# New step sequences for the four compute engines, a new dealing of the PSUM banks and new dummy counts in a chained graph network kernel on eight cores

### What does this kernel compute?

```python
h = maximum(layernorm(x), 0)                       # layer 0: SAGE
agg = (adj @ h) / maximum(adj.sum(-1), 1e-6)
x = x + relu(concat([h, agg]) @ W.T)
h = maximum(layernorm(x), 0)                       # layer 1: attention weights over nodes
q, k = split(h @ W_qk.T); v = h @ W_v.T
w = softmax(((q @ k.T) / 8 * adj).sum(-1), axis=nodes)
x = x + w * v
h = maximum(layernorm(x), 0)                       # layer 2: three graph convolutions
h1 = relu(adj @ (h @ W1) + b1)
h2 = relu(adj @ (h1 @ W2) + b2)
x = x + adj @ (h2 @ W3) + b3
h = maximum(layernorm(x), 0)                       # layer 3: attention diffusion, three hops
Xw = h @ Wv + bv
e = leaky_relu(Xw @ aw[:d] (by column) + Xw @ aw[d:] (by row) + ab, 0.2)
T = adj * exp(e); T = T / (T.sum(-1) + 1e-12)
H = h @ Wk[0] + (T @ h) @ Wk[1] + (T @ T @ h) @ Wk[2] + bk.sum(0)
x = x + relu(H)
```

### Which lines change?

The lists of the four compute engines are replaced by other orders of the same steps, and the steps of TensorE are dealt to the eight PSUM banks anew. No step is added or taken away, and no instruction of a step is changed; every loader, wait rule and buffer depth stays. The dummy transposes go from 5 to 9 ahead of `turn_first/1`, from 5 to 2 ahead of `sage_y/0` and from 12 to 18 ahead of `turn0/1`. In `VECTOR` the first pair's degree and first scaling now stand ahead of the statistics of its second graph, and `degree/1` stands behind `stats0/1`.

```diff
--- before.py
+++ after.py
@@ -14,7 +14,7 @@
 BANKS = 8
 
 WARM_UP = 20
-FILL = {("turn_first", 1): 5, ("sage_y", 0): 5, ("turn0", 1): 12}
+FILL = {("turn_first", 1): 9, ("sage_y", 0): 2, ("turn0", 1): 18}
 DMA_INC = 16
 LAYERNORM_EPS = 1e-5
 DEGREE_EPS = 1e-6
@@ -31,83 +31,83 @@
 
 
 TENSOR = """
-    turn_first/0.0 turn_first/1.1 sage_y/0.2 turn0/1.3 sage0/0.4 sage1/0.5 turn0/2.6 sage_y/1.7 sage_y/2.0 sage1/1.1
-    turn0/3.2 sage0/1.3 sage1/2.4 sage0/2.5 turn1/0.6 sage_y/3.7 turn0/4.0 qkv1/0.1 qkv0/0.2 sage1/3.3 turn0/5.4
-    adj_k/0.5 sage0/3.6 turn1/1.7 logit_row/0.0 sage_y/4.1 sage_y/5.2 qkv1/1.3 sage0/4.4 qkv0/1.5 sage1/4.6 adj_k/1.7
-    turn1/2.0 sage1/5.1 turn0/6.2 prob_col/0.3 logit_row/1.4 turn1/3.5 qkv0/2.6 qkv1/2.7 sage_y/6.0 adj_k/2.1
...
-    diff_z/7.5 diffuse1/6.6 diffuse0/6.7 diffuse0/7.0 diffuse1/7.1
+    turn_first/0.2 turn_first/1.5 sage_y/0.6 turn0/1.1 sage0/0.5 sage1/0.0 turn0/2.6 sage_y/1.3 sage_y/2.7 sage1/1.4
+    sage0/1.3 turn0/3.0 sage1/2.6 turn1/0.7 sage0/2.1 sage_y/3.0 turn0/4.6 qkv0/0.3 qkv1/0.4 sage0/3.3 sage1/3.1
+    turn0/5.6 sage_y/4.0 turn1/1.5 adj_k/0.3 sage_y/5.4 turn0/6.5 logit_row/0.7 qkv0/1.6 sage1/4.0 qkv1/1.7 sage_y/6.5
+    prob_col/0.7 adj_k/1.1 sage0/4.2 turn1/2.7 sage0/5.3 turn1/3.6 turn0/7.4 logit_row/1.5 sage1/5.0 qkv1/2.2
...
+    diff_z/7.5 diffuse1/6.7 diffuse0/6.4 diffuse0/7.0 diffuse1/7.4
 """.split()
 SCALAR = """
-    turn_first/0 split_first/0 split_first/1 adj_hi/0 turn_first/1 split/1 sage_y/0 scale0/1 adj_hi/1 split/2 turn0/1
-    scale0/2 adj_hi/2 sage0/0 turn0/2 sage1/0 sage_y/1 scale0/3 sage_y/2 turn0/3 split/3 adj_hi/3 sage1/1 sage0/1
-    scale0/4 turn1/0 split/4 sage0/2 sage_y/3 sage1/2 turn0/4 qkv1/0 scale0/5 qkv0/0 turn0/5 sage1/3 sage0/3 split/5
-    turn1/1 adj_hi/4 sage_y/4 adj_hi/5 sage_y/5 qkv1/1 softmax/0 sage0/4 qkv0/1 split/6 scale0/6 turn1/2 adj_hi/6
...
-    transition/7 trans/7 diff_z/6 diff_z/7
+    turn_first/0 adj_hi/0 split_first/0 split_first/1 turn_first/1 split/1 sage_y/0 scale0/1 adj_hi/1 turn0/1 scale0/2
+    adj_hi/2 turn0/2 sage1/0 sage0/0 sage_y/1 scale0/3 split/2 sage_y/2 sage0/1 turn0/3 sage1/1 adj_hi/3 sage1/2
+    turn1/0 scale0/4 adj_hi/4 sage0/2 adj_hi/5 sage_y/3 turn0/4 qkv0/0 qkv1/0 scale0/5 sage1/3 turn0/5 sage0/3
+    scale0/6 turn1/1 sage_y/4 turn0/6 split/3 softmax/0 sage_y/5 qkv0/1 split/4 adj_hi/6 qkv1/1 sage_y/6 sage1/4
...
+    trans/6 transition/7 trans/7 diff_z/6 diff_z/7
 """.split()
 VECTOR = """
-    first_stats/0 degree/0 first_stats/1 degree_inv/0 first_scale/0 first_scale/1 turn_first/0 split_first/0
-    split_first/1 degree/1 turn_first/1 stats0/1 moments0/1 degree_inv/1 split/1 stats0/2 moments0/2 degree/2 sage_y/0
-    degree_inv/2 turn0/1 degree/3 stats0/3 moments0/3 degree_inv/3 turn0/2 stats0/4 degree/4 sage_y/1 moments0/4
-    stats1/0 moments1/0 sage_y/2 degree_inv/4 stats0/5 scale1/0 moments0/5 turn0/3 degree/5 split/2 turn1/0
...
-    diffuse1/5 diff_z/7 diffuse1/6 diffuse0/6 diffuse0/7 y0/7 diffuse1/7 y1/7
+    first_stats/0 degree/0 degree_inv/0 first_scale/0 first_stats/1 turn_first/0 first_scale/1 split_first/0
+    split_first/1 turn_first/1 stats0/1 moments0/1 degree/1 degree_inv/1 split/1 stats0/2 moments0/2 degree/2
+    degree_inv/2 sage_y/0 stats0/3 turn0/1 degree/3 moments0/3 degree_inv/3 turn0/2 degree/4 stats0/4 sage_y/1
+    stats1/0 moments1/0 moments0/4 degree_inv/4 sage_y/2 scale1/0 split/2 turn0/3 stats0/5 moments0/5 turn1/0 degree/5
...
+    diff_z/6 diff_z/7 diffuse1/6 diffuse0/6 diffuse0/7 y0/7 diffuse1/7 y1/7
 """.split()
 GPSIMD = """
     rstd_first/0 rstd_first/1 rstd0/1 adj_lo/0 rstd0/2 adj_lo/1 rstd0/3 x1/0 adj_lo/2 rstd1/0 rstd0/4 x1/1 rstd0/5
-    adj_lo/3 x1/2 rstd1/1 x1/3 rstd0/6 adj_lo/4 rstd1/2 adj_lo/5 rstd1/3 rstd0/7 x1/4 rstd1/4 rstd2/0 adj_lo/6 x1/5
-    x2_bias/0 rstd2/1 adj_lo/7 rstd1/5 x1/6 rstd2/2 x1/7 rstd1/6 rstd1/7 rstd2/3 rstd2/4 rstd3/0 x2_bias/1 x3_bias/0
-    rstd2/5 x2_bias/2 rstd3/1 x3_bias/1 x2_bias/3 rstd2/6 rstd3/2 rstd2/7 x2_bias/4 x3_bias/2 x2_bias/5 rstd3/3
-    x2_bias/6 x3_bias/3 rstd3/4 y/0 rstd3/5 x2_bias/7 rstd3/6 x3_bias/4 y/1 x3_bias/5 rstd3/7 x3_bias/6 y/2 y/3 y/4
-    y/5 x3_bias/7 y/6
+    x1/2 adj_lo/3 rstd1/1 rstd0/6 x1/3 adj_lo/4 rstd1/2 adj_lo/5 rstd0/7 rstd1/3 x1/4 adj_lo/6 rstd2/0 x1/5 rstd1/4
+    rstd1/5 rstd2/1 adj_lo/7 x1/6 rstd1/6 x2_bias/0 x1/7 rstd2/2 x2_bias/1 rstd2/3 rstd1/7 x2_bias/2 rstd3/0 rstd2/4
+    x2_bias/3 rstd2/5 rstd3/1 rstd2/6 x2_bias/4 rstd3/2 rstd2/7 rstd3/3 x3_bias/0 x2_bias/5 x2_bias/6 x3_bias/1
+    rstd3/4 x3_bias/2 x3_bias/3 x3_bias/4 x2_bias/7 rstd3/5 y/0 y/1 x3_bias/5 y/2 rstd3/6 rstd3/7 y/3 x3_bias/6
+    x3_bias/7 y/4 y/5 y/6
 """.split()
 
 
```

More of the change, by code:

```diff
@@ L33 @@
 TENSOR = """
-    turn_first/0.0 turn_first/1.1 sage_y/0.2 turn0/1.3 sage0/0.4 sage1/0.5 turn0/2.6 sage_y/1.7 sage_y/2.0 sage1/1.1
-    turn0/3.2 sage0/1.3 sage1/2.4 sage0/2.5 turn1/0.6 sage_y/3.7 turn0/4.0 qkv1/0.1 qkv0/0.2 sage1/3.3 turn0/5.4
-    adj_k/0.5 sage0/3.6 turn1/1.7 logit_row/0.0 sage_y/4.1 sage_y/5.2 qkv1/1.3 sage0/4.4 qkv0/1.5 sage1/4.6 adj_k/1.7
-    turn1/2.0 sage1/5.1 turn0/6.2 prob_col/0.3 logit_row/1.4 turn1/3.5 qkv0/2.6 qkv1/2.7 sage_y/6.0 adj_k/2.1
-    sage0/5.2 qkv1/3.3 turn0/7.4 prob_col/1.5 logit_row/2.6 qkv0/3.7 turn1/4.0 near1/0.1 sage0/6.2 sage1/6.3 adj_k/3.4
@@ new lines @@
+    sage0/1.3 turn0/3.0 sage1/2.6 turn1/0.7 sage0/2.1 sage_y/3.0 turn0/4.6 qkv0/0.3 qkv1/0.4 sage0/3.3 sage1/3.1
+    turn0/5.6 sage_y/4.0 turn1/1.5 adj_k/0.3 sage_y/5.4 turn0/6.5 logit_row/0.7 qkv0/1.6 sage1/4.0 qkv1/1.7 sage_y/6.5
+    prob_col/0.7 adj_k/1.1 sage0/4.2 turn1/2.7 sage0/5.3 turn1/3.6 turn0/7.4 logit_row/1.5 sage1/5.0 qkv1/2.2
+    sage1/6.7 prob_col/1.0 qkv0/2.5 near1/0.1 qkv0/3.3 sage_y/7.0 adj_k/2.2 qkv1/3.4 att_w/0.5 sage0/6.3 logit_row/2.6
+    hid1/0.2 turn1/4.1 adj_k/3.4 sage0/7.3 sage1/7.7 prob_col/2.6 near1/1.0 turn1/5.6 logit_row/3.3 qkv0/4.1 qkv1/4.2
@@ new lines @@
+    near2/0.4 hid1/1.1 adj_k/4.0 turn1/6.7 prob_col/3.5 hid2/0.3 logit_row/4.1 qkv0/5.4 near2/1.2 near1/2.6 qkv1/5.7
+    supp3/0.5 adj_k/5.4 prob_col/4.6 hid1/2.1 logit_row/5.4 gcn0/0.0 near1/3.6 gcn1/0.5 hid2/1.2 near2/2.7 qkv0/6.3
+    prob_col/5.1 qkv1/6.5 supp3/1.1 turn1/7.4 hid2/2.5 adj_k/6.3 hid1/3.6 gcn0/1.4 gcn1/1.1 near1/4.7 logit_row/6.0
+    qkv0/7.3 qkv1/7.2 near2/3.6 adj_k/7.7 prob_col/6.4 turn3/0.3 supp3/2.2 near1/5.1 hid1/4.0 gcn1/2.5 diff_y0/0.6
+    hid2/3.3 gcn0/2.5 diff_y1/0.2 near2/4.7 logit_row/7.4 turn3/1.0 att_rows/0.1 hid1/5.5 supp3/3.2 diff_y0/1.4
@@ new lines @@
+    prob_col/7.5 hid2/4.0 gcn0/3.3 diff_y1/1.2 gcn1/3.1 near2/5.3 near1/6.1 trans/0.0 turn3/2.7 diff_z/0.6 supp3/4.0
+    hid2/5.5 att_rows/1.7 diffuse0/0.2 diff_y0/2.4 gcn1/4.3 hid1/6.0 diff_y1/2.1 trans/1.7 diff_z/1.5 gcn0/4.3
+    att_rows/2.2 near1/7.6 supp3/5.3 diffuse1/0.0 near2/6.2 turn3/3.7 trans/2.4 diffuse1/1.0 hid1/7.5 gcn0/5.1
+    gcn1/5.6 diff_y0/3.7 turn3/4.3 diff_y1/3.6 diffuse0/1.5 hid2/6.1 att_rows/3.2 near2/7.5 diff_y1/4.0 diff_z/2.3
+    supp3/6.1 diff_y0/4.4 diffuse1/2.5 trans/3.2 att_rows/4.7 gcn1/6.1 diffuse0/2.3 gcn0/6.5 hid2/7.6 turn3/5.7
@@ L54 @@
+    diff_z/3.0 diff_y0/5.7 diff_y1/5.5 trans/4.2 supp3/7.1 att_rows/5.2 diff_z/4.7 gcn0/7.4 gcn1/7.3 diffuse0/3.6
+    diffuse1/3.1 turn3/6.2 diffuse1/4.4 diffuse0/4.0 diff_y0/6.2 diff_y1/6.1 trans/5.7 turn3/7.4 att_rows/6.6
+    diff_z/5.5 diff_y1/7.7 diff_y0/7.2 diffuse0/5.6 att_rows/7.5 diffuse1/5.4 trans/6.0 diff_z/6.6 trans/7.3
+    diff_z/7.5 diffuse1/6.7 diffuse0/6.4 diffuse0/7.0 diffuse1/7.4
 """.split()
 SCALAR = """
-    turn_first/0 split_first/0 split_first/1 adj_hi/0 turn_first/1 split/1 sage_y/0 scale0/1 adj_hi/1 split/2 turn0/1
@@ L57 @@
-    scale0/2 adj_hi/2 sage0/0 turn0/2 sage1/0 sage_y/1 scale0/3 sage_y/2 turn0/3 split/3 adj_hi/3 sage1/1 sage0/1
-    scale0/4 turn1/0 split/4 sage0/2 sage_y/3 sage1/2 turn0/4 qkv1/0 scale0/5 qkv0/0 turn0/5 sage1/3 sage0/3 split/5
-    turn1/1 adj_hi/4 sage_y/4 adj_hi/5 sage_y/5 qkv1/1 softmax/0 sage0/4 qkv0/1 split/6 scale0/6 turn1/2 adj_hi/6
-    sage1/4 turn0/6 turn1/3 adj_hi/7 sage1/5 qkv0/2 qkv1/2 scale0/7 softmax/1 sage_y/6 scale2/0 sage0/5 softmax/2
-    turn0/7 turn1/4 qkv1/3 near1/0 qkv0/3 split/7 scale2/1 sage1/6 sage_y/7 sage0/6 hid1/0 split_att/0 near1/1 qkv0/4
@@ L62 @@
[L62 to L71, removed]
@@ L72 @@
-    diff_y0/6 att_rows/6 diff_y1/6 exponent/6 diff_z/5 transition/6 diff_y0/7 att_rows/7 exponent/7 trans/6 diff_y1/7
-    transition/7 trans/7 diff_z/6 diff_z/7
+    turn_first/0 adj_hi/0 split_first/0 split_first/1 turn_first/1 split/1 sage_y/0 scale0/1 adj_hi/1 turn0/1 scale0/2
+    adj_hi/2 turn0/2 sage1/0 sage0/0 sage_y/1 scale0/3 split/2 sage_y/2 sage0/1 turn0/3 sage1/1 adj_hi/3 sage1/2
+    turn1/0 scale0/4 adj_hi/4 sage0/2 adj_hi/5 sage_y/3 turn0/4 qkv0/0 qkv1/0 scale0/5 sage1/3 turn0/5 sage0/3
@@ new lines @@
+    scale0/6 turn1/1 sage_y/4 turn0/6 split/3 softmax/0 sage_y/5 qkv0/1 split/4 adj_hi/6 qkv1/1 sage_y/6 sage1/4
```

(44 more changed lines are left out.)

8 lines of the change are left out of this document (added).

### Where does the old version spend its time?

One profiled execution on the slowest core, in us unless ns is written; L12 is line 12 of the kernel. 1 busy time (PEld: TensorE's weight loads), 2 busy tenths in 40 slices (PEclk: granted clock), 3 DMA queues, 4 the chain that ended last, 5 costly groups with the idle time before them and its releaser, 6 DMA issues.

```text
span 184.1 us, 4286 instructions; the slowest of 8 cores (183.0 to 184.1 us)
## 1 busy us (share of the span) xinstructions
PE 175.5 (95%) x1412; PEld 173.3 (94%) x1412; DVE 142.0 (77%) x474; ACT 119.2 (65%) x284; POOL 89.8 (49%) x165
## 2 busy tenths in 40 slices
...
## 3 DMA queue, kind: packets, MB, share of 16 engines
...
## 4 chain that ended last, share of the span: by engine, by line
PE 91%; DVE 3%; DMA 3%; POOL 1%; ACT 1%; issue 0%; SPq 0%; POOLq 0%; DVEq 0%
PE bank L924 24%; PE bank L926 24%; PE bank L925 24%; PE bank L1064 8%; PE bank L938 6%; DMA given<-in_packed_dram 3%; PE bank L1076 2%; PE bank L1120 1%; PE bank L1098 1%; ACT z_s L515 1%; PE bank L1089 1%; PE bank L1083 0%; PE bank L1109 0%; DVE hT_lo_s L704 0%; POOL rstd L380 0%
## 5 line engine op out<-in xcount | busy, mean ns | idle before, releaser
L374 POOL TENSOR_SCALAR var_eps<-mean_var 128x2 f32<-128x2 f32 x31 | 9.2, 296 | 59.5 <-DVE mean_var L679 58.5
L924 PE MATMUL bank<-w_hop_lo,hT_hi_s 128*128 128x256 f32 (+1 forms) x96 | 28.3, 295 | 0.0
L926 PE MATMUL bank<-w_hop_hi,hT_hi_s 128*128 128x256 f32 (+1 forms) x96 | 27.0, 281 | 0.0
L925 PE MATMUL bank<-w_hop_hi,hT_lo_s 128*128 128x256 f32 (+1 forms) x96 | 27.0, 281 | 0.0
L380 POOL TENSOR_TENSOR rstd<-var_eps,minus_half 128x2 f32<-128x2 f32 x31 | 22.8, 734 | 0.7
L671 DVE BATCH_NORM_STATS2 stats<-given 128x6 f32<-128x256 f32 x62 | 22.8, 410 | 0.1
L515 ACT ACTIVATE z_s<-given,shift,rstd 128x256 f32<-128x256 f32 x32 | 17.4, 594 | 6.4 <-POOL shift L394 6.4
L925 PEld LDWEIGHTS bank<-w_hop_hi,hT_lo_s 128*128 128x128 f32 x96 | 18.2, 190 | 0.0
L924 PEld LDWEIGHTS bank<-w_hop_lo,hT_hi_s 128*128 128x128 f32 x96 | 18.2, 189 | 0.0
L926 PEld LDWEIGHTS bank<-w_hop_hi,hT_hi_s 128*128 128x128 f32 x96 | 18.1, 189 | 0.0
L938 PE MATMUL bank<-ident,z_s 128*128 128x128 f32 x92 | 14.3, 279 | 1.9 <-ACT z_s L515 1.9
...
## 6 DMA issues: line engine op xcount, KB each, us to landing
...
```

The costliest lines, as they stand in the source:

```text
L924: nc.tensor.matmul(out_ap, lh, rl, start=start, stop=False, skip_group_check=True)
L925: nc.tensor.matmul(out_ap, ll, rh, start=False, stop=False, skip_group_check=True)
L926: return nc.tensor.matmul(out_ap, lh, rh, start=False, stop=stop, skip_group_check=True)
```

### What were the times without the change?

| what | before |
| --- | --- |
| time, median of 3 | 185.69 us |
| profiled execution, span of the slowest core (core 4) | 184.1 us |
| spans of all cores in it | 183.0 to 184.1 us |
| TensorE matmuls busy | 175.5 us, 95% |
| VectorE, ScalarE, GpSimd busy | 142.0, 119.2, 89.8 us |
| chain that ended last | TensorE 91%, VectorE 3%, DMA 3%, GpSimd 1%, ScalarE 1% |
| end of TensorE's work to end of span (core 4) | about 3.2 us |

### Did it help?

The kernel now needs 1.2% less time.

The kernel after takes 183.38 us, the median of 4 runs (183.32 to 183.80). The ratio to the kernel before is 0.9876 (95% interval 0.9850 to 0.9902), so 2.3 us less. Measured again on another occasion, beside 13 runs of the kernel before, it was 183.40 us with a ratio of 0.9881 (0.9860 to 0.9901).

A forecast was written before the change was run, and what follows sets the result against it. The prediction took TensorE to bound the kernel. It summed 0.3 us from the earlier start, 0.6 us from the clock and nothing certain from the middle: 185.69 - 0.9 = 184.8 us, range 183.4 to 186.7 us.

The forecast's parts named there:

- the first gain: In the first 20 us, ahead of and behind pair 1's start: 0.3 us from an earlier start, 0.6 us from the clock.
- TensorE bounds the kernel, and its middle is full: TensorE has no idle time from 20 to 180 us on the slowest core; only short stalls can be won or lost.
- The earlier start is worth 0.3 us: VectorE's new order at the start brings pair 1's z, due at 14.49 us, earlier by 0.3 us.
- More dummies shorten the pause and keep the clock up: 0.6 us: Eighteen dummies fill 0.7 us more of TensorE's 1.93 us wait for pair 1; low clock avoided or shortened: 0.6 us.
- Nothing certain from the middle: TensorE from 20 to 180 us: no real work added or removed, other engines' load unchanged, so no gain counted.
- Stalls from the new order might cost up to 1.8 us: In TensorE's full stretch, waits for high or low parts or banks add up to 1.8 us, ending at 186.6 us; slower: 0.30.

The follow-up runs named there:

- run 173: Not a label of a run: "run" is a verb here; the kernels before and after both run 173 matmuls on TensorE from 120 to 140 us.

### Why the time fell further than predicted

The change gave the engines new step orders, the PSUM banks a new dealing and TensorE other numbers of dummy transposes, and the prediction was 184.8 us, 0.9 us less, with a range down to 183.4 us. Measured were 183.38 us, 2.3 us less (ratio 0.9876, 0.9850 to 0.9902). That is at the lower end of the range, and over 2.5 times the gain that was forecast. Direction and place of the first gain were right, its size was not. That the range reached far enough down is luck: most of the earlier start and all of the gain behind it stood in no term. The step on the dummies failed, and one term was missing.

**Main cause.** Two things gave most of the gain, and the second lets the first through. VectorE makes the first z ahead of the statistics that wait for a DMA, which starts pair 1 about 1.1 us earlier and keeps the clock up on most cores; and ScalarE splits the weights of the graph convolution later, so that it doesn't stand before a weight for which it waited until 27.55 us on core 3 of the kernel before. The new start of VectorE's list alone gave 1.2 us (ratio 0.9936, 0.9909 to 0.9963); with one step of ScalarE, `split/4`, moved behind ten others it gave 1.8 us (0.9902, 0.9874 to 0.9930); the whole change gives 2.2 us on the same chip as the latter (0.9881). The first two intervals overlap, but the spans of the cores at full clock are clearer: their mean falls by 0.6 us with the new start alone and by 1.1 us, the whole of the earlier start, with the later split. Everything but the new start and the new dummies gave nothing that shows (1.0001). With the two weight splits put back early in the kernel after, it took 186.5 us, 3.1 us more than with them late, and was slower than the kernel before (1.0047). There the z that waits stands right behind the split, so these 3.1 us aren't what the early splits cost in the kernel before. The share of the last 0.4 us isn't settled (below).

**"TensorE bounds the kernel, and its middle is full": right.** Both kernels run 173 matmuls between 120 and 140 us, and TensorE is busy for all 20 us of it.

**"The earlier start is worth 0.3 us": right in mechanism, mis-sized.** It was 1.1 us: pair 1's first transpose came at 12.6 to 13.4 us instead of 13.8 to 15.0 us. The first z was made at 5.24 us instead of 7.12 us, on the slowest cores. Of that, 1.05 us reached the dummies ahead of pair 1 (10.05 against 11.10 us), and the statistics of pair 1 ended 0.83 us earlier. A further 0.31 us came from something that the prediction never looked for: GpSimd's step `minus_mean` took 0.53 us beside VectorE's `w_self_lo` in SBUF, and 0.22 us without it. Together that is the 1.15 us between 14.49 and 13.34 us. All of it was in the timeline of the kernel before: 0.53 us for one instruction whose median is 0.22 us. The Trainium skill states, in "SBUF — State Buffer", section "Who interferes with whom", that a VectorE instruction with two SBUF inputs contends with a GpSimd instruction that reads SBUF. The trace agrees for `minus_mean`: it and VectorE's step ended within 0.1 us of each other on core 4 (12.01 and 12.09 us). It doesn't show a delay at every such meeting: in the kernel after GpSimd's `rstd` starts at 10.90 us and `w_self_lo` at 10.96 us, and they take 0.71 and 0.68 us, as long as apart from each other in the kernel before (0.71 and 0.67 us).

**"More dummies shorten the pause and keep the clock up: 0.6 us": the step that failed.** A lowered clock does cost what was said: 1.57 us on a core (165.61 against 164.04 us for the same work), and in 32 of 44 executions of the kernel before the slowest core had a lowered clock. The new dummies alone did lower their number, from two cores in five (102 of 248) to 17 of 80. But they took 185.8 us (1.0021, 0.9994 to 1.0048), so the step from the clock to the time failed. On three of eight cores nine dummies took 2.1 us instead of 1.15 us and pair 1 started only at 15.7 to 16.6 us: on one of them TensorE stood for 2.90 us ahead of the first z, the granted clock fell to 0.50, and nine dummies at that level held up the second transpose by 1.9 us. On three others, where pair 1 started early, ScalarE waited 1.04 to 1.41 us for the late weight. In the change itself the earlier start is enough to keep the clock up. With the old dummies in place it shortened the pause ahead of pair 1 from 1.9 to 1.55 us and brought the cores with a lowered clock to 8 of 72, and the kernel after with the old dummies took 183.6 us (0.9890, against 0.9881).

The Trainium skill, "TensorE: Matmul & The Clock Gate", section "Part 1: The HAM clock gate", states that this clock gate is binary, at 1.2 or 2.4 GHz. The trace agrees: stretches inside the slow time show 0.50, and 0.66 and 0.82 are stretches that hold both levels.

**"Nothing certain from the middle": the missing term.** Between pair 1's first transpose and the last matmul (called the stretch) the kernel before needed 164.56 to 165.00 us at full clock, the kernel after 164.02 to 164.10 us on seven of eight cores. Worse for a sum of terms, the middle isn't independent of the start. The weight for `split/4` lands late on some cores, 11.9 to 15.4 us after its issue, and an earlier start doesn't move that. The kernel before came to it about when it was there (0.65 us of wait at most). Started 1.1 us earlier, with the new dummies and ScalarE's order unchanged, it stood there for up to 1.69 us, and the stretch grew to 165.90 us on that core at full clock. An earlier start without a later split gives back on the slowest core what it won.

The sign of it was in the trace of before: ScalarE had a wait for a DMA of 0.62 and 0.65 us on cores 3 and 6, though not on core 4, the one looked at. The Trainium skill, "Perfetto Trace Analysis", section "Tensor Engine Instruction (MATMUL, LD_WEIGHTS)", calls ScalarE, VectorE and GpSimd strict FIFO. The trace agrees: with the splits put back early in the kernel after, no step of ScalarE runs during its 2.10 us at `split/4` on one core, and the z behind it starts as the split ends (27.69 us).

**"Stalls from the new order might cost up to 1.8 us": didn't happen.** Without the new start and the new dummies, the new orders and banks came out at 1.0001 (0.9979 to 1.0023), with a stretch of 164.01 to 164.10 us on cores at full clock. They won half a microsecond on six cores and showed nothing, as the slowest core had a lowered clock in each of ten executions.

**What stays open.** The stretch is 164.6 to 165.1 us with the new start and the later `split/4`, and 164.0 to 164.1 us on most cores of the kernel after. The difference of half a microsecond or more comes with the rest of the new orders and the new bank dealing; they weren't tried apart. VectorE's splits beside GpSimd are shorter there (`w_qkv_lo` 0.95 instead of 1.67 us, the two `w_gcn_lo` 0.67 instead of 0.89 us in the mean), but that this is what TensorE gains is only argued. Also open are a share of the dummies of 0.2 us or so in the kernel after, which of the two splits, third or fourth, costs the 3.1 us when both are early, and why the same weight lands at such different times.
